# Row maxima with an added causal tile on VectorE, and a reordered last pair of attention iterations

### What does this kernel compute?

```python
x = x + attn(layernorm(x))                       # causal, 32 heads of 32, 8 key/value groups
    scores = q @ k.T / sqrt(32)
    scores = where(col > row, finfo.min, scores)
    ctx = (softmax(scores) @ v) ; out = ctx @ Wo
x = x + fake_quant(layernorm(x)) @ fake_quant(ctx_4096)
x = x + ffn_q8_8(layernorm(x))
```

### Which lines change?

The score units lose their mask product. VectorE takes one instruction per head and unit (256 in all) in place of one `reduce_max` per unit (176): it adds a tile of zeros and, in the last 128 columns, the lowest value above the diagonal, writes the sum back to the same PSUM bank and takes the maximum. The tile is a new constant in bfloat16, 128x512. The transposed scores keep their mask product. The output pieces of the second half run one filler step later, and `wo_add` moves behind `sums_inverse`. In iteration 15 the remaining steps are put in a new order, the column sums of the first sequence run ahead of the last `values` in banks 3 and 4, ScalarE's last two `ctx` and an `ot_high` go behind the last exponentials, and the last iteration's normalizer lies in another buffer.

```diff
+        causal = sb("causal", [P, T], BF16)
+        def out_sum(G):
+            return osum if G < NG - 1 else rope[:, 0, :]
@@ ScalarE
-                if g >= 1:
+                if 1 <= g < KV - 1:
                     ctx(g * 2 - 2, 0, g * 16)
...
-                if G:
+                if 0 < G < NG - 1:
                     ot_high(G - 1)
...
-                if g >= 1:
+                if 1 <= g < KV - 1:
                     ctx(g * 2 - 1, 1, g * 16)
+            ot_high(NG - 2)
+            for e in range(2):
+                ctx(2 * KV - 4 + e, e, 16 * (KV - 1))
             ot_high(NG - 1)
@@ VectorE
-                nc.vector.reduce_max(mt[:, G % 2, heads[0]:heads[-1] + 1, qt:qt + 1],
-                                     ps[:, 3 + n % 2, 0:w * len(heads)].rearrange("p (h n) -> p h n", n=w), AX.X).then_inc(s_max, 1)
+                for i, h in enumerate(heads):
+                    part = ps[:, 3 + n % 2, w * i:w * i + w]
+                    last = nc.vector.tensor_tensor_reduce(part, part, causal[:, T - w:T], 1.0, LOWEST, ALU.add, ALU.max,
+                                                          mt[:, G % 2, h, qt:qt + 1])
+                last.then_inc(s_max, 1)
...
-                if g >= 1:
-                    wo_add(g - 1, (g - 1) % 2, FILL, 16 * ((g - 1) // 2 + 1))
                 if g >= 2:
                     ctx(g * 2 - 3, 1)
                 maxes(G, 0, 2)
+                if G == NG - 1:
+                    wo_add(g - 1, (g - 1) % 2, FILL, 16 * ((g - 1) // 2 + 1))
                 if G:
                     sums_inverse(G - 1)
+                if 1 <= g < KV - 1:
+                    wo_add(g - 1, (g - 1) % 2, FILL, 16 * ((g - 1) // 2 + 1))
...
-            ctx(2 * KV - 3, 1)
             wo_add(7, 1, FILL, 64)
             sums_inverse(NG - 1)
             heads_norm(NG - 1)
+            ctx(2 * KV - 3, 1)
@@ TensorE
-                    mm(ps[:, 3 + n % 2, w * i:w * i + w], qstack[0:QK_ROWS, one(G % KV * HG + h), P * qt:P * qt + P],
-                       kstack[0:QK_ROWS, one(G), 0:w], start=True, stop=False)
-                    last = mm(ps[:, 3 + n % 2, w * i + P * qt:w * i + w], ident_m, mask_s, start=False, stop=True)
+                    last = mm(ps[:, 3 + n % 2, w * i:w * i + w], qstack[0:QK_ROWS, one(G % KV * HG + h), P * qt:P * qt + P],
+                       kstack[0:QK_ROWS, one(G), 0:w], start=True, stop=True)
...
-                    c = G - KV
+                c, k = divmod(KT * (G - KV) + i - 1, KT)
...
+            def column_sums(b):
+                pe.wait_ge(ctx_done, KT * (b + 1))
+                if b:
+                    pe.wait_ge(cb_out, b)
+                    pe.wait_ge(o_norm, NG)
+                else:
+                    pe.wait_ge(s_max, UNITS * NG)
+                for h in range(2):
+                    for k in range(KT):
+                        last = mm(two_banks(3 + b)[:, h, :], ones_h[:, :], q2[:, KT * b + k, 512 * h:512 * h + 512],
+                                  start=(k == 0), stop=(k == KT - 1))
+                last.then_inc(cb_done, 1)
...
+            G = NG - 1
+            scores_t(G, G % KV * HG, 0)
+            filler(G, 0)
+            values(G - 1, False)
+            scores_t(G, G % KV * HG, 1)
+            filler(G, 1)
+            filler(G, 2)
+            values(G - 1, True)
+            scores_t(G, G % KV * HG, 2)
+            for i in range(3, 6):
+                filler(G, i)
+            scores_t(G, G % KV * HG, 3)
+            for i in range(6, 9):
+                filler(G, i)
+            column_sums(0)
             values(NG - 1, False)
             values(NG - 1, True)
...
-            column_sums(0)
             output_b1(8)
             output_b1(9)
             column_sums(1)
```

More of the change, by code:

```diff
@@ L24 @@
 F16 = mybir.dt.float16
+BF16 = mybir.dt.bfloat16
 I16 = mybir.dt.int16
@@ L52 @@
 MASKED = -60000.0
+LOWEST = -3.0e38
 EXP_SCALE = 1.0 / (QK_SCALE ** 2 * float(np.sqrt(DH)))
@@ L62, with build @@
 ST_ROWS = QK_ROWS + 2
-def build(nc, x, ctx_in, s1, z1, s2, z2, ffn_wt, ffn_b, weights, rope_t, ident_t, half_t, out):
+def build(nc, x, ctx_in, s1, z1, s2, z2, ffn_wt, ffn_b, weights, rope_t, ident_t, half_t, causal_t, out):
     x_tiles = x.rearrange("b (t p) d -> p (b t) d", p=P)
@@ L94, in build @@
         ident = sb("ident", [P, P], F32)
-        halves = sb("halves", [P, 4, P], F16)
-        ident_h, ident_m, mask_s, mask_st = (halves[:, i, :] for i in range(4))
+        halves = sb("halves", [P, 3, P], F16)
+        ident_h, ident_m, mask_st = (halves[:, i, :] for i in range(3))
         ones_h = sb("ones_h", [P, P], F16)
+        causal = sb("causal", [P, T], BF16)
         s1reg = sb("s1reg", [P, 8192], F32)
@@ L322, in _ @@
             sp.dma_start(halves[:, :, :], half_t.rearrange("s p t -> p s t")).then_inc(const_in, 16)
+            sp.dma_start(causal[:, :], causal_t).then_inc(const_in, 16)
             for i, v in enumerate((s1, s2, z1, z2)):
@@ L567, in ot_high @@
                 act.wait_ge(o_norm, G + 1)
-                nc.scalar.activation(xT[:, 0, G, :], osum, ACT.Copy).then_inc(ot_hi, 1)
+                nc.scalar.activation(xT[:, 0, G, :], out_sum(G), ACT.Copy).then_inc(ot_hi, 1)
             act.wait_ge(w_lo, NCH)
@@ L829, in sums_inverse @@
                 dve.wait_ge(den_done, G + 1)
-                if G:
+                if 0 < G < NG - 1:
                     dve.wait_ge(ot_lo, G)
-                nc.vector.transpose(osum, ps[:, DEN, :]).then_inc(den_rows, 1)
+                nc.vector.transpose(out_sum(G), ps[:, DEN, :]).then_inc(den_rows, 1)
                 dve.wait_ge(den_rows, G + 1)
-                nc.vector.reciprocal(dcol[:, :], dsum[:, :, 0]).then_inc(den_inv, 1)
+                nc.vector.reciprocal(dcol[:, :], out_sum(G).rearrange("p (c r) -> p c r", r=DH)[:, :, 0]).then_inc(den_inv, 1)
                 dve.wait_ge(den_inv, G + 1)
-                nc.vector.transpose(osum, dcol[:, :].unsqueeze(2).broadcast_to([P, T // DH, DH])).then_inc(den_cols, 1)
+                nc.vector.transpose(out_sum(G), dcol[:, :].unsqueeze(2).broadcast_to([P, T // DH, DH])).then_inc(den_cols, 1)
             def heads_norm(G):
@@ L840, in heads_norm @@
                 dve.wait_ge(den_cols, G + 1)
-                nc.vector.tensor_tensor(osum, ps[:, NUM, :], osum, ALU.mult).then_inc(o_norm, 1)
+                nc.vector.tensor_tensor(out_sum(G), ps[:, NUM, :], out_sum(G), ALU.mult).then_inc(o_norm, 1)
             def wo_add(c, slot, bank, visit):
@@ L890, in _ @@
             weight_low(2)
-            dve.wait_ge(const_in, 32)
+            dve.wait_ge(const_in, 48)
             rotate_b(0)
@@ L989, in columns @@
                 dve.wait_ge(cb_done, b + 1)
-                nc.vector.tensor_scalar(cbz[:, b, :], flat(two_banks(4)), qs[:, 15:16], qs[:, 17:18],
+                nc.vector.tensor_scalar(cbz[:, b, :], flat(two_banks(3 + b)), qs[:, 15:16], qs[:, 17:18],
                                         ALU.subtract, ALU.mult).then_inc(cb_out, 1)
@@ L1193, in ot_low @@
                 pool.wait_ge(ot_hi, G + 1)
-                nc.gpsimd.tensor_tensor(xT[:, 1, G, :], osum, xT[:, 0, G, :], ALU.subtract).then_inc(ot_lo, 1)
+                nc.gpsimd.tensor_tensor(xT[:, 1, G, :], out_sum(G), xT[:, 0, G, :], ALU.subtract).then_inc(ot_lo, 1)
             for G in range(NG):
@@ L1402, in _ @@
             pe.wait_ge(setup, 1)
-            pe.wait_ge(const_in, 32)
+            pe.wait_ge(const_in, 48)
             pe.wait_ge(xt_lo, 2 * NT)
@@ L1453, in output, with filler @@
                 return last
-            def filler(G, k):
+            def filler(G, i):
                 if G < KV:
-                    if k == 0:
+                    if i == 0:
                         pe.wait_ge(rope_mul, G + 12 if G else 11)
-                    last = q_project(G, (k,))
-                    if k == KT - 1:
+                    last = q_project(G, (i,))
+                    if i == KT - 1:
                         last.then_inc(proj_done, 1)
-                else:
-                    c = G - KV
[L1465 to L1477, removed]
+                    return
+                if G == KV and i == 0:
+                    return
+                c, k = divmod(KT * (G - KV) + i - 1, KT)
+                if k == 0:
+                    if c:
+                        pe.wait_ge(wo_added, c)
+                    else:
+                        pe.wait_ge(rope_mul, NG + 4)
+                        pe.wait_ge(ot_lo, KV - 1)
+                if c == 0 and k == KT - 1:
+                    pe.wait_ge(ot_lo, KV)
+                last = output(FILL, 0, slice(P * (c // 2), P * (c // 2) + P), c % 2, (k,))
+                if k == KT - 1:
+                    last.then_inc(wo_done, 1)
+            def column_sums(b):
[3 more added lines that the diff above has]
+                    pe.wait_ge(o_norm, NG)
+                else:
+                    pe.wait_ge(s_max, UNITS * NG)
[4 more added lines that the diff above has]
```

(14 more changed lines are left out.)

### Where does the old version spend its time?

The page is one execution under the profiler, slowest core; times in us unless marked ns, Lnnn a source line. Parts: engine busy times, 40 slices in busy tenths (PEclk is TensorE's granted clock), DMA queues, the critical chain, the costliest instruction groups (busy, mean ns, idle before and its releaser), DMA issues.

```text
span 492.1 us, 9896 instructions
## 1 busy us (share of the span) xinstructions
PE 456.7 (93%) x3986; PEld 259.9 (53%) x3986; DVE 364.5 (74%) x625; ACT 300.0 (61%) x302; POOL 285.5 (58%) x157
## 2 busy tenths in 40 slices
PE   0899999998999999999989999998889999999886
PEld 0775454554555565555545556555444444446542
DVE  5899766876777778777758777886475468799775
ACT  4684251316766876766858797789833412787632
POOL 5002651435899999999956877778820890607000
PEclk9999999998999999999989999999989999999999
DMA  8463595420321111111143202332266011000044
GB/s 343 160 240 108 180 287 156 179 75 23 125 83 55 33 40 52 46 55 55 35 150 109 82 35 103 110 107 102 73 217 254 24 41 43 1 1 2 1 173 173
DMA packets 21025, 50.84 MB, mean 103 GB/s; under 512 B 4848, under 2 KB 10096, under 8 KB 19696
## 3 DMA queue, kind: packets, MB, share of 16 engines
q1 hardware_dynamic: 19680, 41.70, 24.6%
q10 hardware_dynamic: 1296, 8.45, 4.9%
HBM read 40.57 MB, written 9.44 MB: 102 GB/s over the span
## 4 chain that ended last, share of the span: by engine, by line
PE 67%; DVE 16%; POOL 5%; ACT 5%; issue 3%; DMA 3%; SPq 0%; ACTq 0%; DVEq 0%; POOLq 0%
PE ps L1273 14%; PE ps L1451 12%; PE ps L1357 9%; PE ps L1338 7%; PE ps L1318 7%; PE ps L1586 5%; PE ps L1340 3%; PE ps L1320 3%; DVE stat L758 2%; PE ps L1541 2%; PE ps L1298 2%; DMA qstack<-in_x 2%; DVE mt L816 2%; ACT s1reg L558 1%; DVE wo_reg L1018 1%
## 5 line engine op out<-in xcount | busy, mean ns | idle before, releaser
L816 DVE TENSOR_REDUCE mt<-ps 128x1 f32<-128x512 f32 (+3 forms) x176 | 108.3, 636 | 32.0 <-PE ps L1320 31.6
L558 ACT ACTIVATE s1reg<-ps 128x1280 f32<-128x1280 f32 x64 | 78.8, 1232 | 55.7 <-PE ps L1340 55.7
L1273 PE MATMUL ps<-xT,wqx 128*128 128x512 f16 x384 | 95.3, 380 | 0.0
L1451 PE MATMUL ps<-wo_reg,xT 128*128 128x512 f16 x384 | 92.9, 378 | 2.4 <-POOL xT L1194 2.4
L1318 PE MATMUL ps<-kreg,qstack 96*128 96x512 f16 (+3 forms) x256 | 66.8, 304 | 3.9 <-DVE mt L816 1.8
L1338 PE MATMUL ps<-qstack,kreg 98*128 98x512 f16 (+3 forms) x256 | 58.2, 304 | 0.3 <-ACT s1reg L558 0.3
L1190 POOL TENSOR_TENSOR s1reg<-s1reg 128x1280 f16<-128x1280 f32 x19 | 49.7, 2623 | 12.2 <-ACT s1reg L564 12.2
L1451 PEld LDWEIGHTS ps<-wo_reg,xT 128*128 128x128 f16 x384 | 35.3, 97 | 37.1 <-POOL xT L1194 2.7
L1273 PEld LDWEIGHTS ps<-xT,wqx 128*128 128x128 f16 x384 | 35.0, 98 | 32.8 <-issue 0.3
L1190 POOL TENSOR_TENSOR wkv<-s1reg,wkv 128x1280 f16<-128x1280 f32 x18 | 47.2, 2630 | 8.8 <-ACT wkv L564 8.8
L1171 POOL TENSOR_TENSOR s1reg<-s1reg 128x512 f32<-128x512 f32 x11 | 16.0, 1450 | 60.5 <-DVE s1reg L807 60.5
(11 more groups left out here) (129 smaller groups left out, 963.1 us busy)
## 6 DMA issues: line engine op xcount, KB each, us to landing
s1reg<-in_weights ACTq DMA_DIRECT2D x8, 1024.0 KB, 5.3
s1reg<-in_ctx SPq DMA_DIRECT2D x16, 512.0 KB, 4.3
qstack<-rope_scratch SPq DMA_DIRECT2D x48, 128.0 KB, 2.6
rope_scratch<-s1reg SPq DMA_DIRECT2D x40, 128.0 KB, 2.2
qstack<-in_x SPq DMA_DIRECT2D x8, 512.0 KB, 5.6
s1reg<-in_x SPq DMA_DIRECT2D x16, 256.0 KB, 3.2
out<-s1reg SPq DMA_DIRECT2D x7, 512.0 KB, 2.7
s1reg<-in_L_ffn_weight SPq DMA_DIRECT2D x5, 512.0 KB, 5.9
```

The costliest lines, as they stand in the source:

```text
L558: nc.scalar.activation(ebuf[:, j % 2, :], st_ps[:, 0:SCORES], ACT.Exp, scale=EXP_SCALE, bias=P_LOG_SCALE).then_inc(e_done, 1)
L816: nc.vector.reduce_max(mt[:, G % 2, heads[0]:heads[-1] + 1, qt:qt + 1], ps[:, 3 + n % 2, 0:w * len(heads)].rearrange("p (h n) -> p h n", n ...
L1273: last = mm(out_ap, w(ws, k), xT[:, xs, KT * b + k, :], start=(k == 0 and n == 0), stop=(k == KT - 1 and n == 2))
L1451: last = mm(ps[:, bank, :], xT[:, os, KT * b + k, t], wo_sb[:, ws, 4 * h:4 * h + 4, k, :], start=(k == 0 and n == 0), stop=(k == KT - 1 an ...
```

### What were the times without the change?

| what | before |
|---|---|
| time, median of 3 runs | 495.21 us (494.41 to 498.25) |
| the profiled execution's own time | 493.96 us |
| span of its profile | 492.1 us |
| mean granted TensorE clock | 0.99 |
| busy: PE / DVE / ACT / POOL | 456.7 / 364.5 / 300.0 / 285.5 us |

### Faster or slower?

The edit saved 2.5% of the run time.

The changed kernel takes 483.56 us (median of 4 runs, 479.77 to 484.70) where the kernel before took 495.21 us: a ratio of 0.9749, 95% interval 0.9699 to 0.9798. Its profiled execution took 483.82 us, with a span of 481.9 us (492.1 before, so 10.2 us less in the profile).

What follows compares the result with a forecast made beforehand. The prediction took TensorE as nearly never idle in the attention stretch, with GpSimd close behind in the first half. Gains of 4.2, 1.8, 1 and 3 us, together about 10 us, gave 485 us, range 477 to 494.

Steps and rivals of the forecast that it cites:

- lighter iterations: Attention loop without score mask products: 0.6 us from each of seven first-half iterations, 0.3 from each of six second-half ones.
- 1 us ahead of the loop: Scores computed before the attention loop: without their mask products they save 1 us.
- 3 us in the tail: Last iterations: column sums (3.6 us) fill TensorE's idle time, GpSimd gains some 2 us; 3 of 5.6 us counted.
- priced at 0.95: Score side of an iteration: 16 mask products hold TensorE for about 0.95 us.
- GpSimd caps what a lighter TensorE can give: First half: GpSimd, busy 96.98 of 103.50 us, limits the gain to about 0.9 us in each of seven iterations.
- VectorE fits: Attention loop: with five more maxima an iteration, VectorE reaches 13.6 of 14.8 us, and 14.2 of 15.3 in the second half.
- The rival: VectorE's maxima: 0.3 us more each lifts it to 16.3 and 16.9 us, above both periods; about 511 us; slower 0.11.
- close up: Last iterations: GpSimd, busy 22.78 of 26.60 us, gains some 2 us when ScalarE's extra work leaves the chain.

### Why the forecast of 485 us came out, and which of its steps missed

The forecast was 485 us (477 to 494), by lighter iterations (6 us), 1 us ahead of the loop and 3 us in the tail. The measured 483.56 us lies in the range, but the 11.65 us are put together otherwise, and that the sum came so near is in part luck: the lighter iterations were put 2.7 us too high, and about 4 us around iteration 8 that were not in the sum made up for it. **The main cause is three gains that nearly add: the order of the work alone brings 1.9% (487.28 us against 496.98), of which the output pieces a step later are 1.0% (491.66 us), and the maxima without mask products alone bring 1.0% (491.62 us).** The rest of the order, iteration 15 and the column sums, is then some 0.9% by difference. The intervals of these shares are about 0.7 points either way. Part of the order's gain is the clock: its mean was 0.995 to 0.996 in four runs with the order alone, and 0.985 to 0.992 in seven of the kernel before. With such intervals 2.9% for the parts against 2.5% for the whole does not show by itself that they overlap. In the profiles one place does: from the low half of iteration 13's output to that of iteration 15's it took 20.56 us before, 19.33 with the maxima alone, 19.48 with the order alone and 19.45 with both.

*A gain of about 4 us was not in the sum.* The forecast did not name iteration 8 at all. There TensorE stood 2.42 us for the low half of head group 7, and ran the next microseconds at a clock of 0.50 and 0.73. With the output pieces moved by one step, and masks and iteration 15 as before, the stretch from the start of iteration 8 to the low half of its output fell from 31.93 to 27.31 us: 2.28 us of it idle time, 1.70 us the clock that fell behind the pause (three stretches of 2 us at 0.92, 0.50 and 0.73; at 1.00 without the pause), and some 0.65 us a piece of the output that only moved to iteration 15. The wait stood as an entry of its own in the chain of waits of the kernel before (GpSimd's L1194, then L1451 at 248.71 us); a sum made of mean periods hides what happens once.

*The lighter iterations, 6 us, were too much.* The step put 0.6 us on each of seven iterations and 0.3 on each of six; the periods fell by 0.36 and 0.23 us, 3.3 us together over iterations 1 to 7 and the five behind iteration 8. TensorE's load did fall: it was busy 88.56 of 88.56 us in iterations 2 to 7 and is busy 84.10 of 86.39, 0.74 us an iteration less, where the mask products were priced at 0.95. The cause of the cap was wrong, too: "GpSimd caps what a lighter TensorE can give" does not hold. With 4.10 us of GpSimd's work taken out of those six iterations the stretch took 86.40 us, as before that. By the chain of waits, a ring through TensorE, ScalarE and one GpSimd operation takes 14.40 us, and a shorter score unit shortens little of it; that this ring alone sets the period is read from the chain, and no link of it was made shorter to test it.

*VectorE fits, as forecast, but the price was set too high.* The forecast had VectorE at 13.6 and 14.2 us an iteration; it is busy 12.4 (74.68 over six) and 13.0 us (52.13 over four). The rival, in which each maximum costs 0.3 us more and the kernel ends at 511 us, did not come: with one plain maximum per unit, 11 an iteration in place of the sixteen with the tile, the changed kernel takes 484.29 us, ratio 0.9750 against 0.9749. The instruction with 512 columns takes about 0.70 us, and the read of its result, 0.14 us in the records, overlaps the next maximum. In a row without a wait, maxima of 128 columns mostly start 0.25 us apart and those of 256 columns 0.38 us; a straight line leaves 0.12 us for an instruction without columns, its read included (an estimate), where the forecast had 0.235 us, from two rows' busy times divided by their counts, and nearly as much again for the reads, for which no row stood. The Trainium skill, "VectorE: DVE Perf Modes", section "Two Vector instructions with no wait between them", has an operation that also writes out its accumulator as two instructions; the trace agrees, with 256 reads for 256 maxima.

*The scores ahead of the loop, 1 us, came, though the later start of iteration 0 hides it.* Iteration 0 began 2.60 us later in the profile of the changed kernel, behind a wait of 3.3 us for a transfer of the rotated queries (1.1 us before) and at a granted clock of 0.83 from 80 to 90 us (1.00 before). Both belong to that execution and not to the change: the kernel before with less of GpSimd's work also waited 3.3 us there, and its iteration 0 began at 118.93 us. From the end of this wait, where the first score unit starts, to the start of iteration 0 it takes 37.65 us in the kernel before, and 36.53 us with the maxima alone, both at a clock of 1.00. So the gain is 1.1 us. Of the shorter iteration 0, 14.49 us against 15.95, part is not the change: the clock was 0.89 there in the kernel before. Iterations 0 and 1 together took 30.90 us before, 30.20 with the output pieces moved and the masks as before, where they have the same work at a clock of 1.00, and 29.50 in the changed kernel.

*The tail, 3 us, was right in size and half right in cause.* From the low half of iteration 13 to the end the time fell by 3.75 us. The column sums did go into idle time: TensorE's wait ahead of the last `values` fell from 3.04 to 0.24 us, and the 16 products of 3.61 us that stood behind them after a wait of 0.88 us stand there no more, while two new waits of VectorE's context and zero-point steps, 1.19 and 0.54 us, take some of it back. But GpSimd did not close up: from the low half of iteration 13 to that of iteration 14 it takes 14.44 us in place of 14.31. The next low half follows after 5.01 us in place of 6.25, and the clock goes with that: in the kernel before it was 0.72, 0.50 and 0.92 from 358 to 364 us, behind the pause of 3.04 us. With the maxima alone the pause is as long, 3.08 us, but the clock stayed at 1.00 behind it, and the low half follows after 5.04 us. This is the place named above where the parts do not add, and the gain of the maxima alone there goes with the clock of that execution.

### What carries over to other kernels?

In a loop that is tight on one engine, look at the chain of waits for waits that happen once, at the change of a phase: one pause of TensorE can cost its own length and most of that again by the clock behind it (2.28 and 1.70 us here), and a shift of one step may take both. Measure a stretch from the event that starts it: from the start of the span, a wait and a clock of one execution hid a gain of 1.1 us. When an engine is busy 97% of a stretch it need not be the cap; follow the chain round one whole iteration and see which of its operations lie on the ring, and test it by taking work off. To price a change of two parts, run each alone on the same chip.

### What was not expected of the hardware?

- Behind a pause of TensorE of 2.42 us, which ended at 248.71 us, the granted clock was 0.50 from 250 to 252 us (that is the lower of its two levels, 1.2 GHz) and 1.00 again from 254 us. With the maxima alone a pause of 2.94 us did the same: 0.86, 0.50 and 0.78 in three stretches of 2 us. Ahead of the pause the clock stood at 1.00 in both, with TensorE busy 88.56 of 88.56 us in the six iterations ahead in the kernel before. Without the pause the clock stayed at 1.00 there, with the DMA engines as busy (a share of 0.95 from 246 to 248 us). The fall is not certain: behind a pause of 3.04 us ahead of the last `values` the clock was 0.72, 0.50 and 0.92 in the kernel before, and behind one of 3.08 us at the same place it stayed at 1.00 with the maxima alone.
- VectorE's added causal tile is nearly free in time per column: 702 ns for 128x512, 568 for 128x384, 453 for 128x256 and 322 for 128x128, in PSUM in place with a bfloat16 tile from SBUF, against 689 and 543 ns for a plain maximum of 512 and 384 columns.
